# GpSimd's scatters and gathers beside the expert pairs: one at a time, each at a step of TensorE of its own, in place of runs of four

### Which function is being tuned?

```python
# x: 8 x 512 x 256
q = elu(x @ Wq + bq) + 1;  k = elu(x @ Wk + bk) + 1;  v = x @ Wv + bv     # 16 heads of 16
attn = einsum('bhsd,bhde->bhse', q, einsum('bhsd,bhse->bhde', k, v))
x = layernorm(x + (sigmoid(x @ Wg + bg) * attn) @ Wo + bo)

scores = softmax(x @ gate_w.T)                  # 16 experts in 4 groups
# the best 2 groups by their maximum, then the best 4 experts of those; c[token, expert] = score
y = einsum('tei,eid,te->td', silu(x @ w1[e]) * (x @ w3[e]), w2, c)
z = silu(x @ ws1) * (x @ ws3) @ ws2             # shared expert
out = layernorm(x + y + z)
```

### What was edited?

The waits of GpSimd ahead of runs of four are replaced by one wait ahead of every scatter and gather. There are two kinds of steps for each pair: an even one waits for a pair's first products, an odd one for the last product of a pair of some two before. The 64 scatters are spread over steps 0 to 82, the 64 gathers over steps 6 to 91.

```diff
+            def product_done(first, step):
+
+                if step % 2 == 0 or step < 4:
+                    pool.wait_ge(h_ready, first + step // 2 + 1)
+                else:
+                    pool.wait_ge(ys_ready, first + step // 2 - 1)
+
             def gather(k):
 
                 w, i = k // WT, k % RING
                 b, t = k // TT, k % TT
-                if 0 < k < WT:
-                    pool.wait_ge(h_ready, NPAIR + (3 * k if k < WT - TT else 3 * WT - 13 + 2 * (k - WT + TT)))
                 if k >= RING:
                     pool.wait_ge(combined, TOP_K * (k - RING + 1))
                 for j in range(TOP_K):
+                    if k < WT:
+                        product_done(NPAIR, 6 + (TOP_K * k + j) * 87 // (TOP_K * WT))
                     pool.indirect_dma_start(y_got[i][:, j, :], None, ys_dram[w],
...
-            for i in range(WT):
-                if i > 0:
-                    pool.wait_ge(h_ready, 5 * i // 2)
-                dispatch(rows[first + TOP_K * i:first + TOP_K * (i + 1)])
+            for i in range(TOP_K * WT):
+                product_done(0, i * 84 // (TOP_K * WT))
+                dispatch(rows[first + i:first + i + 1])
```

### Where does the old version spend its time?

How to read it: one execution, slowest core, us unless ns; L and a number is a source line. 1 busy time by engine, 2 the same in 40 slices (tenths; PEclk the granted TensorE clock), 3 DMA queues, 4 the chain that set the end, 5 groups by cost and what they waited for, 6 DMA issues and landing times.

```text
span 644.9 us, 13463 instructions
## 1 busy us (share of the span) xinstructions
PE 497.1 (77%) x3532; PEld 354.3 (55%) x3555; DVE 431.5 (67%) x1200; ACT 304.6 (47%) x659; POOL 290.6 (45%) x334
## 2 busy tenths in 40 slices
PE   1899898878988969889989778889988899771200
PEld 1355464445554635777777566767877786431100
DVE  1457768677666586768777444568778785775754
ACT  3427646465252534466666555656666565121000
POOL 1001106755464740256456400275546462777773
PEclk9999999988989889899999999999999999997655
DMA  7021174765752230388689877598888874334342
GB/s 203 33 82 44 46 255 138 254 239 165 283 214 74 90 114 2 111 272 289 218 294 291 297 249 238 190 284 266 262 277 270 286 220 147 99 116 128 91 130 98
DMA packets 64091, 118.63 MB, mean 184 GB/s; under 512 B 9760, under 2 KB 23088, under 8 KB 64048
## 3 DMA queue, kind: packets, MB, share of 16 engines
q1 hardware_dynamic: 51216, 84.55, 39.5%
q0 software_dynamic: 12288, 33.57, 16.5%
q10 hardware_dynamic: 544, 0.00, 0.0%
HBM read 55.17 MB, written 62.91 MB: 183 GB/s over the span
## 4 chain that ended last, share of the span: by engine, by line
PE 36%; DVE 15%; issue 12%; POOL 12%; SPq 10%; DMA 9%; ACT 5%; ACTq 0%; DVEq 0%; POOLq 0%
POOL wa_stage L452 4%; PE t L1340 4%; PE h_even L1149 4%; PE h_even L1151 3%; PE h_odd L1149 3%; PE h_odd L1151 3%; PE h_odd L1150 3%; PE h_even L1150 3%; DMA kv<-expert_in 3%; DMA stage<-in_L_ffn_w 3%; POOL gate L452 3%; POOL q_fm L452 2%; SPq L327 2%; PE t L1156 2%; SPq L296 2%
## 5 line engine op out<-in xcount | busy, mean ns | idle before, releaser
L440 POOL DMA_INDIRECT expert_in<-x_all,slots x128 | 131.2, 1025 | 101.6 <-PE h_odd L1151 39.5
L1044 DVE TENSOR_TENSOR wa_lo<-bias_heads,wa_hi 128x256 bf16<-128x256 f32 x96 | 41.0, 427 | 58.0 <-ACT wa_hi L642 56.4
L452 POOL DMA_INDIRECT wa_stage<-expert_out,result_of x64 | 62.7, 979 | 24.3 <-issue 17.3
L1340 PE MATMUL t<-ident,kv 128*128 128x128 f32 x384 | 58.8, 276 | 13.3 <-DMA kv<-expert_in 10.9
L452 POOL DMA_INDIRECT q_fm<-expert_out,result_of x32 | 31.9, 997 | 72.4 <-DMA expert_out<-q_exp 56.5
L426 POOL TENSOR_SCALAR neg_mean<-mv 128x4 f32<-128x4 f32 x16 | 4.6, 290 | 132.0 <-DVE mv L699 131.8
L1025 DVE TENSOR_TENSOR xsT_lo<-t,xsT_hi 128x512 bf16<-128x512 f32 x72 | 49.5, 689 | 9.5 <-ACT xsT_hi L617 7.2
L1340 PEld LDWEIGHTS t<-ident,kv 128*128 128x128 f32 x384 | 44.3, 142 | 19.2 <-DMA kv<-expert_in 7.1
L1151 PE MATMUL h_even<-xsT_hi,we_lo 128*128 128x256 f16 x192 | 52.8, 275 | 0.0
L1150 PE MATMUL h_even<-xsT_lo,we_hi 128*128 128x256 bf16 x192 | 52.8, 275 | 0.0
L1149 PE MATMUL h_even<-xsT_hi,we_hi 128*128 128x256 f16 x192 | 52.7, 274 | 0.0
(11 more groups left out here) (222 smaller groups left out, 1500.8 us busy)
## 6 DMA issues: line engine op xcount, KB each, us to landing
kv<-expert_in SPq DMA_DIRECT2D x96, 256.0 KB
expert_out<-k_exp SPq DMA_DIRECT2D x48, 256.0 KB
expert_out<-q_exp SPq DMA_DIRECT2D x48, 256.0 KB, 3.4
expert_in<-wa_stage SPq DMA_DIRECT2D x16, 512.0 KB, 5.5
expert_in<-wa_stage SPq DMA_DIRECT2D x32, 256.0 KB, 2.1
stage<-in_L_ffn_w SPq DMA_DIRECT2D x48, 128.0 KB
x_in<-in_L_attn_x SPq DMA_DIRECT2D x8, 512.0 KB, 4.2
out<-gated SPq DMA_DIRECT2D x8, 512.0 KB, 3.1
```

The costliest lines, as they stand in the source:

```text
L440: pool.indirect_dma_start(xs_dram[b // WB], bass.IndirectOffsetOnAxis(ap=slots[:, b, t, j:j + 1], axis=0), x_all[:, b, t, :], None).then_i ...
L452: pool.indirect_dma_start(y_got[i][:, j, :], None, ys_dram[w], bass.IndirectOffsetOnAxis(ap=result_of[:, b, t, j:j + 1], axis=0)).then_inc ...
L1044: dve.tensor_tensor(aT_lo[r % 2][:, :], a_pair, aT_hi[r % 2][:, :], ALU.subtract).then_inc(at_lo_ready, 1)
L1340: last = pe.transpose(t_bank[r % 2][:, c * 2 * P + i * P:c * 2 * P + (i + 1) * P], xs[r][:, i, c * P:(c + 1) * P], ident[:, :])
```

### What were the times without the change?

| | before |
|---|---|
| time, median of 3 (lowest to highest) | 641.67 us (640.61 to 643.86) |
| profiled execution: its own time / span in the trace | 646.61 us / 644.9 us |
| busy: TensorE / VectorE / ScalarE / GpSimd | 77% / 67% / 47% / 45% |
| TensorE busy, 280 to 295 us / 370 to 385 us | 13.15 of 15 / 12.01 of 15 us |
| TensorE's waits for token loads, 345 to 400 us | 6.9 us |
| GpSimd: one scatter / one gather, median | 0.96 us / 0.95 us |
| gather, issue to landing, lowest / median / highest | 2.7 / 3.1 / 5.1 us |
| TensorE's granted clock, share of full, 280 to 560 us | 1.00 |

### What happened to the run time?

The edit hardly moved the run time (+0.37%).

| | before | after |
|---|---|---|
| time, median of 42 runs each (lowest to highest) | 643.61 us (639.89 to 648.88) | 646.01 us (641.24 to 650.41) |
| ratio to the kernel before, 95% interval | 1 | 1.0037 (1.0020 to 1.0055) |
| profiled execution: its own time / span | 646.61 / 644.9 us | 646.80 / 645.0 us |
| both waves of pairs in the profile | 283.8 us | 287.2 us |
| VectorE's waits for gathers, 405 to 545 us | 3.4 us | 12.8 us |

The kernel is slower by 0.37%, some 2.4 us. The two profiled executions are alike in length only by chance, so the comparison has to be made by stage. "Both waves" runs from TensorE's first transposes of a pair (259.28 us before, 257.64 after) to GpSimd's first gather of wave 1, which waits for the last stored result of the pairs (543.11 and 544.80 us).

The account below looks back on a forecast made before the run. Beside the expert pairs TensorE was taken to set the pace, with SyncE's chain doing so from 345 to 400 us. A 3 us gain less a 2 us cost gave -1 us, 640.5 us; the range was 636 to 647 us.

Parts of the forecast that it names:

- The later scatters don't delay wave 1's loads: Second wave of loads: last scatter goes near 383 us, lands by 387, before the last fill at 394.1; no delay.
- The gain of 3 us from removed bursts: TensorE's token-load waits, 260 to 540 us: half of 4.0 us outside 345 to 400 us, plus 1 us inside.
- The cost: four waits of VectorE of 2 to 3 us: At each of the first four tiles VectorE waits some 2 to 3 us for a last gather issued at its adding pair.
- a pair or more ahead: Tiles after the first four: their gathers are issued a pair or more ahead; no cost was counted for them.
- A third of that reaches TensorE, 2 us: VectorE has near one pair of slack, so a third of its wait at the first four tiles, 2 us, reaches TensorE.
- the sum -3 + 2: Whole kernel: load time won from bursts, -3 us, plus late-gather waits reaching TensorE, +2 us, gives -1 us, 640.5 us.

### Why was the prediction wrong?

The prediction was 640.5 us, 1 us below the kernel before (641.67 less 1 is 640.7): a gain of 3 us from spreading the bursts of scatters and gathers, less a cost of 2 us from gathers that land late. The measured change is +2.4 us (ratio 1.0037, 1.0020 to 1.0055, so 1.3 to 3.5 us), the other way. That the 646.01 us measured lie within the range of 636 to 647 us is no support: the kernel before took 643.61 us in 42 runs, against 641.67 in the three from which the prediction started.

**The main cause.** GpSimd's four gathers of a tile are now released one by one, the last of them at the very pair in which VectorE adds the tile in, or just before it. VectorE's order of work is fixed, so it stands still until the gather lands, and its work for the next pairs, which TensorE needs, stands with it. The whole change with every gather released four pairs earlier, and nothing else altered, took 0.9980 of the kernel before (0.9947 to 1.0014) where the change took 1.0037, with VectorE's waits down from 12.8 us to 4.9. With only the first four of the sixteen tiles released earlier it took 1.0003 (0.9981 to 1.0025). And with GpSimd's old scatters and its gathers in the old runs of four, but held back to the change's pairs, it took 1.0070 (1.0037 to 1.0103).

The fourth tile shows it best. In the kernel before, its last gather (GpSimd, start and duration, then the idle time) was issued at 433.28 us, and VectorE's first sum of it ran at 444.16, 10.9 us later, with no wait. From two timelines of the kernel before, of GpSimd and VectorE:

```profile
433.28 0.95 POOL L452 DMA_INDIRECT wa_stage<-expert_out,result_of  x1 [0.30 <-issue]
...
444.16 0.48 DVE L1055 SCALAR_TENSOR_TENSOR x_all<-wa_stage,c_of_slot,x_all 128x256 f32<-128x256 f32 x1
```

The same two in the kernel after, and two rows of TensorE's timeline behind them:

```profile
441.44 1.10 POOL L459 DMA_INDIRECT wa_stage<-expert_out,result_of  x1 [0.80 <-PE h_odd L1157]
...
446.68 0.49 DVE L1061 SCALAR_TENSOR_TENSOR x_all<-wa_stage,c_of_slot,x_all 128x256 f32<-128x256 f32 x1 [2.69 <-DMA wa_stage<-expert_out,result_of]
...
447.90 0.65 PE L1346 MATMUL t<-ident,kv 128*128 128x128 f32 x4 [1.27 <-DVE xsT_lo L1031]
...
423.59 0.28 PE L1373 MATMUL y<-we_hi,wa_hi 128*128 x1 [2.23 <-DVE wa_lo L1050]
```

The gather goes out 8 us later, takes 5.2 us to land, VectorE waits 2.69 us for it, and TensorE then waits 1.27 us for VectorE. The last row shows a wait passed on at the first tile: 2.23 us of TensorE behind a VectorE that had waited 5.20. And in the change with early gathers, from its timelines of GpSimd and VectorE, the last gather is issued 11.9 us ahead again, and nothing waits:

```profile
431.70 0.95 POOL L459 DMA_INDIRECT wa_stage<-expert_out,result_of  x1 [0.30 <-issue]
...
443.56 0.48 DVE L1061 SCALAR_TENSOR_TENSOR x_all<-wa_stage,c_of_slot,x_all 128x256 f32<-128x256 f32 x1
```

The first tile is another matter. Its gathers can't go out before the results are stored, whatever step they wait for: its last gather was issued at 416.83 us in the kernel after and at 416.61 in the change with early gathers, where VectorE still waits 4.01 us:

```profile
422.90 0.48 DVE L1061 SCALAR_TENSOR_TENSOR x_all<-q_fm,c_of_slot,x_all 128x256 f32<-128x256 f32 x1 [4.01 <-DMA q_fm<-expert_out,result_of]
```

So most of the 5.20 us there is not the steps' doing. From this gather's issue to VectorE's sum it took 5.8 to 6.5 us in the five versions that wait ahead of each single gather and 4.6 to 5.0 us in the three that send runs of four, one profile each; why isn't shown.

The row of the gather on GpSimd gives 0.95 to 1.10 us, and this is no guide to when the data are there. The Trainium skill, "Perfetto Trace Analysis", section "DMA Instruction — SWDGE (GPSIMD)", says why: the profiled end is when the last descriptor has been written, and not when the data have moved. This trace agrees: 1.10 us of GpSimd, 5.2 us to the end of VectorE's wait. Issue to landing was 3.1 us in the median before and 3.6 after, up to 6.3.

**Point by point.**

- *The later scatters don't delay wave 1's loads, since SyncE's last fill of zeros lands after them.* Right. The last scatter started at 380.06 us and the last fill landed at 391.3. With the scatters changed alone the kernel took 0.9993 (0.9961 to 1.0026).
- *The gain of 3 us from removed bursts.* Oversized. TensorE's waits for token loads between 260 and 540 us were 10.9 us before, 10.7 after, 10.0 with the scatters changed alone and 9.9 with the whole change and early gathers. The prediction took half of the 4.0 us of them outside 345 to 400 us, and 1 us inside, as the bursts' doing; no row before showed that a burst had caused a single one of those waits. The best estimate of what the change gains when its gathers come in time is 0.2%, 1.3 us, with an interval that runs from a gain of 3.4 us to a loss of 0.9.
- *The cost: four waits of VectorE of 2 to 3 us.* The right mechanism, and in sum the right size. At the first four tiles VectorE waited 5.20, 0, 1.31 and 2.69 us, 9.2 in all against 8 to 12 forecast. Part of that is luck: over half of it is the first tile's, where releasing the gathers early takes away only 1.2 us (5.20 to 4.01). The other 3.6 us (before: 1.1) fell on tiles that the prediction held to be safe, with gathers "a pair or more ahead": 1.45 us at 469.94, 0.47 at 531.33 and 1.68 at 537.27. A pair is about 3 us, and a landing took up to 6.3.
- *A third of that reaches TensorE, 2 us.* Too low. A third of four waits of 2 to 3 us is 2.7 to 4 us, or 1.9 to 3.2 with the 2.3 us taken off that VectorE waited already. Measured, the whole change and the same with early gathers differ by 0.57% (1.0037 less 0.9980), 3.7 us, with an interval of some 1.2 to 6.1 us, for 7.9 us of VectorE's waits (12.8 less 4.9). A share of a third is not contradicted, but neither is a half.

So the sum -3 + 2 is by the best estimates -1.3 + 3.7. The step that failed is the gain: 3 us of TensorE's load waits were put down to bursts without a row that tied one of them to a burst, and spreading the bursts took away 0.2 us of them (10.9 to 10.7). The cost was sized too low besides, 2 us against 3.7. Each of the two terms taken alone still lies inside its wide interval; their sum, -1 us against +2.4 (1.3 to 3.5), does not.

**What fell on the way.** That single gathers cost by meeting each pair's load and store is not so: with the old scatters and single gathers four pairs earlier the kernel took 1.0003 (0.9973 to 1.0034), and with runs of four as late as the change's 1.0070 (1.0037 to 1.0103). How many are sent at once makes no difference that these runs can show; when the last one is sent does.

**What stays open.** Whether spreading gives a small gain of its own: the interval of the change with early gathers holds both a gain of 0.5% and no gain. How the cost splits over the tiles, beyond the larger part for the first four. And why the first tile's gathers took longer to land where GpSimd waits ahead of each.

### What carries over to other kernels?

For a transfer whose reader has a fixed place in its engine's order, count from the issue of the last piece to that place, in pairs or in us, and compare it with the longest landing in the profile (5.1 us before, 6.3 after), not with the median and not with the issuing engine's row. Spreading a run of four over its period moves the last piece by nearly a whole period (here 8 us, where VectorE adds a tile about every 8), so the first wait has to move forward by as much. Where the data themselves come late, as at the first tile here, no earlier release helps. A gain from smoother traffic should be counted only for waits that a row ties to the burst: compare the consumer's waits inside and outside the bursts first.

### What did the runs show of the hardware that was not expected?

A wait of TensorE in the middle of the pairs can cost more than its length, since the work behind it can run at the lower clock. Stretches of 4 us of the kernel after (window and its length, busy us with instructions for TensorE, its weight loads, VectorE, ScalarE and GpSimd, then the granted clock as a share of full, the DMA share and GB/s):

```profile
472.00:476.00 4.00, 2.93 (x26) 2.19 (x23) 3.81 (x11) 2.43 (x7) 2.02 (x3) 1.00 0.72 209
476.00:480.00 4.00, 2.22 (x11) 1.79 (x12) 1.62 (x5) 1.41 (x3) 0.00 (x0) 0.65 1.01 352
480.00:484.00 4.00, 4.00 (x35) 3.52 (x34) 2.19 (x6) 2.16 (x5) 1.89 (x2) 0.92 0.58 200
```

and of the version with the gathers changed alone:

```profile
424.00:428.00 4.00, 1.18 (x8) 0.86 (x9) 2.80 (x7) 1.11 (x4) 1.23 (x2) 0.94 0.61 206
428.00:432.00 4.00, 4.00 (x25) 3.19 (x24) 3.57 (x10) 1.96 (x6) 0.63 (x2) 0.63 0.43 151
```

TensorE was busy for 1.18 of 4 us, and in the next stretch it was busy all the time and got 25 matmuls done at a mean clock of 0.63, where 39 are usual in such a stretch of pairs: part of it at 1.2 GHz in place of 2.4. Four matmuls of one shape from TensorE's timeline of the kernel after show the two levels, a start every 0.21 us and then every 0.11 us:

```profile
479.33 0.42 PE L1155 MATMUL h_even<-xsT_hi,we_hi 128*128 128x256 f16 x1
479.54 0.42 PE L1156 MATMUL h_even<-xsT_lo,we_hi 128*128 128x256 bf16 x1
...
482.04 0.27 PE L1155 MATMUL h_odd<-wa_hi,we_hi 128*128 128x256 f16 x1
482.15 0.27 PE L1156 MATMUL h_odd<-wa_lo,we_hi 128*128 128x256 bf16 x1
```

Between 405 and 545 us such drops appear in the three versions whose gathers are late throughout (the change, its gathers with the old scatters, and the late runs of four; at 476, 428 and 512 us) and in none of the other five, the kernel before among them. But only the second stands right behind a wait for VectorE that a gather (the first tile's) held up, 2.89 us. The other two stand behind a wait for a token load, of 1.90 us (with 0.95 us for VectorE a little earlier) and 2.05 us, and that the late gathers caused these isn't shown. Nor does every such pause bring a drop: in the kernel after TensorE was busy for 1.77 us from 420 to 424 and 2.38 us from 424 to 428, and its clock stayed at 1.00. The drop in the kernel after takes 0.35 x 4 + 0.08 x 4 = 1.7 us of full clock, at most. Drops at 392 to 404 us, ahead of the first gather, appear in late and early versions alike and tell nothing about the change. The Trainium skill, "TensorE: Matmul & The Clock Gate", section "HAM oscillation — how this bites in real kernels", describes this pattern, with waits of 3 to 5 us for data behind which the next work starts at the lower clock. These traces agree in the pattern, with shorter waits of 1.90 to 2.89 us; no run here separates the share of the loss that goes by way of the clock.
